# Third layer of a four-layer graph network in one stage: row gathers run during the sums of weights, through a DRAM ring

### What does this kernel compute?

```python
def _L2_gnn_ref(x, edge_index, w_i, w_j):
    idx_j, idx_i = edge_index            # source, target
    e = (x @ w_i)[idx_i] + (x @ w_j)[idx_j]
    e = jnp.where(e > 0, e, 0.01 * e)
    alpha = _segment_softmax(e, idx_j, n)    # softmax over the edges that share a source
    msgs = alpha[:, None] * x[idx_j]
    return jax.nn.relu(jax.ops.segment_sum(msgs, idx_i, num_segments=n))

x = _layernorm(x + _L2_gnn_ref(x, edge_index, w_i, w_j))
```

### What was edited?

One stage, `layer2`, takes the place of `edges2v_near`, `store_sums` and `edges2` for the inputs at hand; the old stages stay for other inputs and are skipped. It has two loops over the 104 groups. In both, GpSimd gathers the rows (128 columns) of two groups in a turn, in order, into a ring of four buffers; SyncE copies each landed group into a DRAM area (`SPILL`, 512 KB a group), and ScalarE copies the next indices of a buffer as soon as its rows have landed. Sums loop: ScalarE scales the one-hot tile of the sources by the weights as it copies it from PSUM, where GpSimd multiplied the other one-hot before, and keeps the weights in `NUM`. Adding loop: SyncE fetches the rows of each group from `SPILL`; the reciprocal of each edge's sum comes from 24 bfloat16 matmuls a group with the one-hot of its source (the reciprocals split in three bfloat16 parts) and three VectorE instructions. The fourth layer's index load moves to `rest2`.

```diff
-        T2 = dram("table2", (NP, D + 1))
+        T2 = dram("table2", (NP, D))
         T3 = dram("table3", (R * NP, D))
+        SPILL = dram("rows_ahead", (GROUPS, P, U * D))
...
-        ROWS = sb("ROWS", [W, 2, U * P], BF)
-        SELT = sb("SELT", [W, 2, U * P], BF)
+        ROWSF = sb("ROWSF", [P, U * P])
+        SELTF = sb("SELTF", [P, U * P])
+        SIDE = sb("SIDE", [P, U * P])
+        ROWS = ROWSF[0:W, :].bitcast(BF).rearrange("p (q e) -> p q e", q=2)
+        SELT = SELTF[0:W, :].bitcast(BF).rearrange("p (q e) -> p q e", q=2)
+        SELB = SIDE[:, 0:U * W].bitcast(BF).rearrange("p (q u n) -> p q u n", q=2, u=U)
+        WE3 = SIDE[:, U * W:U * W + U * DR].bitcast(BF).rearrange("p (q u r) -> p q u r", q=2, u=U)
...
-        def store_sums():
-            stored = sem("ss_stored")
-            with nc.Block() as block:
-                @block.sync
-                def _(sp):
-                    sp.dma_start(T2.rearrange("(b p) f -> p b f", p=P)[:, :, D:D + 1], RDEN[:].unsqueeze(2),
-                                 allow_slow_non_contiguous=True).then_inc(stored, 16)
-                    sp.wait_ge(stored, 16)
...
+            LAND = [ROWSF[:], SELTF[:], PROD[:, 0:L], SIDE[:, 0:L]]
...
+            def spill(sp, group, slot, lap):
+                sp.wait_ge(gathered[slot], lap * (16 * U) + 16 * U)
+                pass_wait(sp)
+                sp.dma_start(SPILL[ds(group, 1)].rearrange("o p f -> p (o f)"), GSF[:, slot]).then_inc(kept_rows[slot], 16)
+
+            def more_indices(act, group, slot, lap):
+                act.wait_ge(gathered[slot], lap * (16 * U) + 16 * U)
+                pass_wait(act)
+                k = act.snap(group * U + 4 * U, min_val=0, max_val=K + AHEAD - U)
+                a.copy(IC[:, slot * U:(slot + 1) * U], SRC[:, ds(k, U)]).then_inc(ic_ready, 1)
+
+            def sp_group(sp, turn, b):
+                at = turn * RING + b
+                sp.wait_ge(pe_done, at + 1)
+                sp.wait_ge(kept_rows[b], turn * 16 + 32)
+                pass_wait(sp)
+                sp.dma_start(LAND[b], SPILL[ds(at, 1)].rearrange("o p f -> p (o f)")).then_inc(landed[b], 16)
+                sp.wait_ge(lo_hot, at + (GROUPS + 2))
+                pass_wait(sp)
+                sp.dma_start(LOB[:, 1 - b % 2, :], LOD[ds(turn * (RING * L) + (b + 1) * L, L)].unsqueeze(0)
+                             .to_broadcast([P, L])).then_inc(lo_in[1 - b % 2], 16)
+
+            def sp_laps(sp, first, end, nodes0, nodes1, spill1):
+                with sp.Fori(first, end) as lap:
+                    for h in range(2):
+                        turn = lap * 2 + h
+                        for b in range(RING):
+                            sp_group(sp, turn, b)
+                        if h == 0:
+                            spill(sp, lap * 4 + 54, 2, lap + 13)
+                            spill(sp, lap * 4 + 55, 3, lap + 13)
+                        elif spill1:
+                            spill(sp, lap * 4 + 56, 0, lap + 14)
+                            spill(sp, lap * 4 + 57, 1, lap + 14)
+                        if (nodes0, nodes1)[h]:
+                            n, blk = chunk_of(turn)
+                            store_rows3(sp, S, n, blk, 2)
...
+                        with sp.Fori(0, LAPS // 2) as lap:
+                            for h in range(2):
+                                turn = lap * 2 + h
+                                for b in range(RING):
+                                    i = edge(turn, b)
+                                    sp.wait_ge(lo_hot, i + 2)
+                                    pass_wait(sp)
+                                    sp.dma_start(LOB[:, 1 - b % 2, :],
+                                                 LOD[ds(turn * (RING * L) + (b + 1) * L, L)].unsqueeze(0)
+                                                 .to_broadcast([P, L])).then_inc(lo_in[1 - b % 2], 16)
+                                    sp.wait_ge(row_hot, i + 1)
+                                    sp.wait_ge(terms, i + 1)
+                                    at = group_of(sp, turn, b)
+                                    pass_wait(sp)
+                                    load_windows(sp, reg, at, b % 2, T2W, 3, row_in, win_in)
+                                spill(sp, lap * 4 + 2 * h, 2 * h, lap)
+                                spill(sp, lap * 4 + 2 * h + 1, 2 * h + 1, lap)
+                        spill(sp, 52, 0, 13)
+                        spill(sp, 53, 1, 13)
+                        sp.wait_ge(w_in, 48)
+                        sp.wait_ge(settled, 1)
+                        sp_laps(sp, 0, 1, False, False, True)
+                        sp_laps(sp, 1, 2, False, True, True)
+                        sp_laps(sp, 2, 12, True, True, True)
+                        sp_laps(sp, 12, 13, True, True, False)
...
+                        with act.Fori(0, LAPS // 2) as lap:
+                            for h in range(2):
+                                turn = lap * 2 + h
+                                for b in range(RING):
+                                    i, q = edge(turn, b), b % 2
+                                    k8 = act.snap(turn * (U * RING) + (b + 1) * U, min_val=U, max_val=K)
+                                    act.wait_ge(z_ready, i + 2)
+                                    a.activation(WE[:, q, :, 0], ZL[:, q, :, 0], ACT.Exp).then_inc(w_ready, 1)
+                                    act.wait_ge(w_ready, i + 1)
+                                    a.copy(NUM[:, ds(k8, U)], WE[:, q, :, 0])
+                                    act.wait_ge(place_ready, i + 2)
+                                    act.wait_ge(summed, i + 1)
+                                    pass_wait(act)
+                                    for u in range(U):
+                                        ins = a.activation(PLACE[:, q, u, :],
+                                                           PS[3 + 2 * q + u // 4][:, (u % 4) * P:(u % 4 + 1) * P],
+                                                           ACT.Copy, scale=WE[:, q, u, 0:1])
+                                    ins.then_inc(place_copied, 1)
+                                more_indices(act, lap * 4 + 2 * h, 2 * h, lap)
+                                more_indices(act, lap * 4 + 2 * h + 1, 2 * h + 1, lap)
...
+                        with pool.Fori(0, LAPS) as turn:
+                            for b in range(RING):
+                                pool.wait_ge(ic_ready, edge(turn, b) + 1)
+                                pool.wait_ge(kept_rows[b], turn * 16 + 16)
+                                pass_wait(pool)
+                                for u in range(U):
+                                    pool.indirect_dma_start(
+                                        out=GS[:, b, u, :], out_offset=None, in_=T2,
+                                        in_offset=bass.IndirectOffsetOnAxis(
+                                            ap=IC[:, b * U + u:b * U + u + 1], axis=0)).then_inc(gathered[b], 16)
+                    pool.nop()
+
+                def add_group(q):
+                    for u in range(U):
+                        last = t.matmul(PS[0][:, 0:NB], PLACE[:, q, u, :], BLOCK[:, q, u, :], start=False, stop=False)
+                    last.then_inc(summed, 1)
+
+                def own_sums(q):
+                    for u in range(U):
+                        for r in range(3):
+                            last = t.matmul(PS[7][:, u * NB:(u + 1) * NB], LOT[:, q, u * P:(u + 1) * P],
+                                            RSPLIT[:, r, :], start=r == 0, stop=r == 2)
+                    last.then_inc(own_ready, 1)
+
+                def pe_group(pe, turn, b):
+                    i, q = edge(turn, b), b % 2
+                    pe.wait_ge(lo_hot, i + (GROUPS + 4))
+                    pe.wait_ge(own_taken, i + 1)
+                    own_sums(1 - q)
+                    pe.wait_ge(sel_ready, i + 1)
+                    pe.wait_ge(landed[b], turn * 16 + 16)
+                    pe.wait_ge(added, i + 1)
+                    for u in range(U):
+                        last = t.matmul(PS[q][:, 0:W], LAND[b][:, u * D:(u + 1) * D], SEL[:, q, u, :],
+                                        start=u == 0, stop=u == U - 1)
+                    last.then_inc(pe_done, 1)
...
+                        with pe.Fori(0, LAPS) as turn:
+                            for b in range(RING):
+                                i, q = edge(turn, b), b % 2
+                                pe.wait_ge(lo_hot, i + 3)
+                                for u in range(U):
+                                    for r in range(3):
+                                        last = t.matmul(PS[1 + q][:, u * NB:(u + 1) * NB],
+                                                        LOT[:, q, u * P:(u + 1) * P], SPLIT[:, r, :],
+                                                        start=r == 0, stop=r == 2)
+                                last.then_inc(v_ready, 1)
```

(179 more changed lines are left out.)

287 lines of the change are left out of this document (238 added, 49 removed).

### What did one profiled run look like?

How to read it: one execution, slowest core, us unless ns; L and a number is a source line. 1 busy time by engine, 2 the same in 40 slices (tenths; PEclk the granted TensorE clock), 3 DMA queues, 4 the chain that set the end, 5 groups by cost and what they waited for, 6 DMA issues and landing times. The chain is left out here.

```text
span 6084.5 us, 61146 instructions
## 1 busy us (share of the span) xinstructions
PE 2434.4 (40%) x15195; PEld 2214.9 (36%) x15195; DVE 2034.8 (33%) x5316; ACT 813.4 (13%) x1866; POOL 3294.7 (54%) x3495
## 2 busy tenths in 40 slices
PE   3344444434323333332999833334334222222221
PEld 3233333333323333332999822323323122222221
DVE  3344443444312222223777612222222122222224
ACT  1011121111100000000222201111111010100112
POOL 1555555555466666663111266666665566666664
PEclk6555555555555655555555555555555565665665
DMA  3222222222112222221222212222222243443433
GB/s 82 59 58 59 59 59 57 60 59 59 42 45 47 47 47 46 48 47 37 83 85 84 72 46 55 55 57 59 55 55 52 83 113 106 116 113 106 113 108 91
DMA packets 382812, 414.09 MB, mean 68 GB/s; under 512 B 111946, under 2 KB 281374, under 8 KB 382606
## 3 DMA queue, kind: packets, MB, share of 16 engines
q0 software_dynamic: 108064, 223.66, 15.3%
q1 hardware_dynamic: 268050, 186.77, 10.9%
q10 hardware_dynamic: 6656, 3.21, 0.2%
HBM read 330.84 MB, written 83.80 MB: 68 GB/s over the span
## 5 line engine op out<-in xcount | busy, mean ns | idle before, releaser
L528 POOL DMA_INDIRECT G<-table,IC x3328 | 3145.8, 945 | 2057.2 <-issue 1049.5
L2416 DVE TENSOR_TENSOR_SCAN GW<-BIG,GW,PS 128x512 f32<-128x512 bf16 x208 | 266.2, 1280 | 977.3 <-DMA BIG<-run_mask 609.1
L576 DVE TENSOR_TENSOR BIG<-BIG,PS 128x96 f32 x315 | 79.8, 253 | 1509.1 <-remote 1359.0
L2378 PE MATMUL PS<-IDENT,GW 128*128 128x128 f32 x840 | 190.0, 401 | 888.5 <-issue 583.3
L990 PE MATMUL PS<-SEL,GW 128*128 128x96 f32 x1664 | 385.8, 423 | 277.1 <-DVEq L1053 161.6
L2378 PEld LDWEIGHTS PS<-IDENT,GW 128*128 128x128 f32 x840 | 157.1, 213 | 912.5 <-issue 598.3
L1318 PE MATMUL PS<-SEL,G 128*128 128x96 f32 x1664 | 366.3, 412 | 277.2 <-DVE SEL L561 156.4
L990 PEld LDWEIGHTS PS<-SEL,GW 128*128 128x128 f32 x1664 | 360.5, 326 | 289.1 <-DVEq L1053 167.6
L1318 PEld LDWEIGHTS PS<-SEL,G 128*128 128x128 f32 x1664 | 354.5, 323 | 284.0 <-DVE SEL L561 159.5
L2147 PE MATMUL PS<-SEL,G 128*128 128x96 f32 x1664 | 329.1, 381 | 179.7 <-DVE SEL L2187 93.6
L2147 PEld LDWEIGHTS PS<-SEL,G 128*128 128x128 f32 x1664 | 315.6, 292 | 193.7 <-DVE SEL L2187 97.3
(11 more groups left out here) (302 smaller groups left out, 3392.9 us busy)
## 6 DMA issues: line engine op xcount, KB each, us to landing
running_max<-BIG SPq DMA_DIRECT2D x105, 512.0 KB
G<-table,IC POOLq DMA_INDIRECT x3328
ROWS<-edge_places SPq DMA_DIRECT2D x209, 192.0 KB
G<-source_in_block SPq DMA_DIRECT2D x105, 256.0 KB, 3.3
BIG<-run_mask SPq DMA_DIRECT2D x104, 256.0 KB
table<-BIG SPq DMA_DIRECT2D x49, 256.0 KB
BIG<-xT SPq DMA_DIRECT2D x1, 3125.0 KB, 12.7
BIG<-x SPq DMA_DIRECT2D x24, 128.0 KB
```

Source lines behind the costliest of these rows:

```text
L528: pool.indirect_dma_start(out=G[:, b, u, 0:width], out_offset=None, in_=table, in_offset=bass.IndirectOffsetOnAxis(ap=IC[:, b * U + u:b * ...
L2378: last = t.transpose(PS[4 + 2 * q + u // 4][:, (u % 4) * P:(u % 4 + 1) * P], RM[:, q, u * P:(u + 1) * P], IDENT[:])
L2416: v.tensor_tensor_scan(RM[:, q, h * 512:(h + 1) * 512], MB[:, q, h * 512:(h + 1) * 512], PS[2 * q + h][:], before, ALU.min, ALU.max).then_ ...
```

### How long did it take before?

| quantity | value |
| --- | --- |
| median of three executions | 6080.1 us |
| the profiled execution's own time | 6086.85 us |
| its span in the profile | 6084.5 us |
| TensorE (PE) busy over the span | 2434.4 us, 40% |
| VectorE (DVE) busy | 2034.8 us, 33% |
| ScalarE (ACT) busy | 813.4 us, 13% |
| GpSimd (POOL) busy | 3294.7 us, 54% |
| mean granted TensorE clock | 0.549 of full speed |
| sums of weights (`edges2v_near`), groups | 2890 to 3461 us |
| adding pass (`edges2`), first gather to last group's end | 3481 to 4714 us |

### Faster or slower?

Slower: a run takes 3.1% more time than it did.

The changed kernel takes 6270.3 us (median), the kernel before 6082.7 us beside it: ratio 1.031, 95% interval 1.0296 to 1.0324, 188 us slower. In the two profiles the span grew by 158.7 us, from 6084.5 to 6243.2.

What follows compares the result with a forecast made beforehand. TensorE was taken to bound the sums phase, and gather bursts with late TensorE answers to cost both phases: 883 + 1114 = 1997 us, perhaps 15 more, against 570 + 1248 and some 30. Forecast 6190 us, 5720 to 6390.

Steps and rivals of the forecast that it cites:

- the slower side: Whole kernel: a slower result was given chance 0.55, the same 0.05, faster 0.40.
- its own sum: Both loops: 1997 us, with perhaps 15 more, against 570 + 1248 and some 30 before; about 150 us more.
- the sums loop is bound by TensorE: Loop summing the weights: TensorE busy 564 us of 570 before, so no idle time to absorb waits.
- a burst costs about 12 us: Each burst of 16 gathers: VectorE waits 12.1 us for TensorE, from 642.1 us in 53 waits.
- the sums term: Loop summing the weights: 571 us plus 26 bursts of 12 us each, 883 us.
- 606 + 208 = 814 us: Adding loop without waits: 1248 less 642 us of old work, plus 2 us x 104 for its own reciprocals.
- Its waits: Adding loop: 25 bursts of 12 us each, 300 us of waiting.
- The term: Adding loop in all: 606 us of work, 208 for reciprocals and 300 of waits, 1114 us.
- one more skipped stage: Outside the two loops: skipping one more old stage adds perhaps 15 us.
- The rival that would have made the kernel faster: Both loops: waits vanish as buffers free on landing; 571 + 814 us, kernel about 5650; faster in all had 0.40.
- stuck answers from TensorE: Old adding stage, during gather bursts: matmuls issued at 4119.39 are added by VectorE only at 4133.71, after the last gather.

### Why was the prediction right?

The main cause, outright: while GpSimd issues row gathers (each an indirect transfer of 128 rows), TensorE's results reach the other engines late, and a few microseconds later it issues its matmuls only singly or a few at a time. In the changed kernel 18 us inside a burst of 16 gathers hold 49 matmuls, the 18 us after it 192. The change put about 26 such bursts into the loop that sums the weights, which keeps TensorE busy without a gap, so that loop grew from about 588 us (first score matmul at 2877.8 to the end of the last sum at 3466.4) to 972. With the gathers left out, and everything else kept, it took 584 us; with the rows read by plain transfers of the same size from SyncE it took 587 us. Against the 384 us lost there, the loop that adds the rows gained about 216 us (1235 to 1019), and the gap between the two went from 12 us to 3. That makes 159 us, as much as the two profiled executions differ by (158.7); by the medians the whole kernel became 188 us slower (6082.7 to 6270.3 us).

Point by point (forecast 6190 us, 5720 to 6390, with the slower side a little likelier; its own sum was about 150 us more than before, and 188 were measured):

- The forecast said that the sums loop is bound by TensorE and has nothing to absorb waits with. Right: TensorE was busy 564 of 570 us before, and 571.6 of 584 us in the new loop without gathers.
- It took over from the old adding pass that a burst costs about 12 us, since VectorE had lost 642.1 us there in 53 waits for TensorE, and it said that nothing in the change would remove this. Right in kind. In size the sums loop lost (972 - 584) / 26 = 14.9 us a burst, so the sums term was forecast at 883 us and measured 972.
- It sized the adding loop's own work at 606 + 208 = 814 us. Measured without gathers: 800 us. The 606 were 1248 us of the old pass less the 642.1 us of waits, but of these 37.5 us, in three waits, lie ahead of that pass (604.6 us in 50 waits lie in it); read rightly the term would have been 851, so that 814 came so near is in part luck. Its waits were put at 300 us and were 1019 - 800 = 219, or 8.8 us for each of about 25 bursts: here TensorE has slack, since without gathers it was busy 475 of the 800 us. A part may also be its granted clock, 0.62 with the gathers and 0.66 without. The term was forecast at 1114 us and measured 1019. The two misses, 89 us too little and 95 too much, cancel, which is luck: the mechanism was right, and its price was too low where TensorE is the limit and too high where it is not.
- It added perhaps 15 us for one more skipped stage, which rested on no row. The first score matmul did come 14.7 us later (2877.8, then 2892.5), with VectorE idle 19.5 us ahead of the stage in place of 9.3, but behind the two loops 13.6 us were saved, so this changed the total by about nothing.
- The rival that would have made the kernel faster, 571 + 814 us for the two loops and 5650 us in all, is what the kernel does when no gathers are issued: 584 + 800 us, and 0.928 of the time before (about 5645 us on the scale of the 6082.7). The step that fails in it is that the waits came from the old ring, where a buffer became free only after its matmul. They come with the issue of gathers, whatever releases the buffer.
- What the forecast called stuck answers from TensorE is there in the new kernel as it was in the old one: 24 score matmuls that had ended by 3316.3 us were taken up by VectorE at 3323.4, and eight that had ended by 3316.5 at 3330.5. The new timeline shows a second thing, which the forecast did not have: some 4.5 us into the burst the next matmuls themselves start late, singly or a few at a time, mostly 0.7 or 1.4 us apart, with no wait that the profile shows. Whether the first brings about the second is not shown.

Three other reasons are ruled out by runs. The ring's stores and fetches: without them the loops took 966 and 997 us, against 972 and 1019. The new bodies: without gathers they run at TensorE's pace. The DMA engines' load: the plain reads ran at 178 GB/s without loss, while a burst moves 75 GB/s. What was not separated is the gather by index from GpSimd's issue as such, since no plain transfer was issued by GpSimd; nor the scattered rows from the same 1024 rows that every plain read took. What it is inside the chip that delays TensorE stays open.

The Trainium skill has a page that bears on this, "Runtime: NRT & Kernel Launch", section "Instruction fetch mechanics": each sequencer fetches its instructions in blocks over a DMA queue of its own, the cost is mostly hidden, and a taken branch outside of what is held forces a fetch. The gaps of issue (0.3 to 2.6 us in the burst shown, with nothing waited for) look like it, but the trace speaks against it here: from 3100 to 3800 us of the changed kernel, with some 19 bursts, the DMA queues that carry instructions moved no packet, and the answers that came late were of matmuls that had already started. Halving TensorE's loop body left the loop at 972 us.

### What carries over to other kernels?

Before row gathers by GpSimd are moved under another stage, look in the timeline at what TensorE does while they are issued, and when the other engines take up its results: neither a low share of DMA (0.25 here) nor a GpSimd with nothing else to do means that they are free. Here the loop with slack on TensorE paid 8.8 us for 16 gathers (20 us of issue), the one bound by TensorE 14.9. If they have to go there, short bursts with gaps cost less: 8 at a time in place of 16 gave back 117 us of 388; and where the rows can be had by plain transfers from SyncE they cost next to nothing (587 us against 584).

### What did the runs show of the hardware that was not expected?

- TensorE slows to single matmuls, 49 in 18 us instead of 192, while another engine issues indirect transfers that it does not wait for, at a granted clock of 0.50 inside and outside of the burst.
- The slowing does not begin with the burst: in the case shown it begins 4.5 us after its first gather, and it ends 2.8 us after the issue of its last.
- In a burst, what TensorE has finished is taken up late, 7.1 us after its end for the score matmuls shown, against 0.04 us after the burst; VectorE's result in the same burst is taken up after 0.04 us.
- 512 KB in rows of 512 bytes, read by one transfer from SyncE, landed in 4.6 us (median of its issues in the sums loop), where eight gathers take GpSimd 10 us to issue:

```profile
G<-table SPq DMA_DIRECT2D x54, 512.0 KB, 4.6
```
